# Three reduced-precision passes, a GpSimd power and new orders in a graph and attention kernel

**Profile.** How to read it: one execution, slowest core, us unless ns; L and a number is a source line. 1 busy time by engine, 2 the same in 40 slices (tenths; PEclk the granted TensorE clock), 3 DMA queues, 4 the chain that set the end, 5 groups by cost and what they waited for, 6 DMA issues and landing times.

```text
span 213.9 us, 4045 instructions; the slowest of 8 cores (211.8 to 213.9 us)
## 1 busy us (share of the span) xinstructions
PE 200.1 (94%) x1355; PEld 118.6 (55%) x1355; DVE 155.0 (72%) x441; ACT 111.7 (52%) x235; POOL 41.6 (19%) x41
## 2 busy tenths in 40 slices
PE   5699799999999999999999999999999999999970
PEld 2244244655346556486555775757677776576440
DVE  2459983493868782679868888898778686996744
ACT  8932121243771348923359745799484679442111
POOL 3004330010000000300000307560596920000000
PEclk9999999999999999999999999999799999999996
DMA  5999999999999997860000000000000000000000
GB/s 130 300 306 323 338 339 327 264 327 338 345 333 327 308 286 238 221 228 18 3 0 2 0 9 12 5 0 0 3 0 3 2 3 0 3 3 15 0 0 12
DMA packets 10564, 28.72 MB, mean 134 GB/s; under 512 B 1200, under 2 KB 2096, under 8 KB 10544
## 3 DMA queue, kind: packets, MB, share of 16 engines
q1 hardware_dynamic: 10544, 28.46, 41.9%
HBM read 28.19 MB, written 0.26 MB: 133 GB/s over the span
## 4 chain that ended last, share of the span: by engine, by line
PE 77%; DVE 10%; DMA 5%; issue 3%; ACT 2%; SPq 2%; DVEq 0%; ACTq 0%
PE bank_A L1342 21%; PE bank_O L1455 6%; DMA strips<-adj_rows 5%; PE bank_S L1421 4%; PE bank_E L1356 4%; PE bank_A L1442 3%; PE bank_E L1442 3%; PE bank_O L1471 3%; PE bank_S L1442 2%; PE bank_A L1421 2%; PE bank_M L1421 2%; PE bank_M L1372 2%; DVE probs L803 2%; PE bank_M L1364 2%; PE bank_M L1455 1%
## 5 line engine op out<-in xcount | busy, mean ns | idle before, releaser
L1342 PE MATMUL bank_A<-blocks,xn 128*128 128x512 f32 x128 | 61.0, 599 | 1.7 <-DVE xn L922 1.7
L1342 PEld LDWEIGHTS bank_A<-blocks,xn 128*128 128x128 f32 x128 | 22.7, 190 | 23.0 <-issue 22.2
L803 POOL TENSOR_TENSOR probs<-probs 128x768 f32<-128x768 f32 (+3 forms) x12 | 18.5, 1550 | 86.8 <-PE bank_O L1455 86.2
L994 DVE TENSOR_REDUCE chunk_max<-bank_S 128x1 f32<-128x512 f32 (+1 forms) x39 | 24.4, 625 | 9.4 <-PE bank_S L1421 9.1
L1421 PE MATMUL bank_S<-keys,queries 96*128 96x512 f32 (+1 forms) x39 | 19.0, 486 | 0.0
L945 DVE CUSTOM_DVE_ANT_0 strips<-strips,blocks 128x512 f32<-128x512 f32 (+3 forms) x24 | 14.3, 605 | 2.9 <-DMA strips<-adj_rows 2.6
L803 POOL TENSOR_TENSOR blocks<-blocks 128x1024 f32<-128x1024 f32 x6 | 14.2, 2379 | 9.4 <-PE bank_O L1455 8.8
L1310 PE MATMUL bank_S<-ident_bf 128*128 128x512 bf16 x48 | 13.2, 419 | 2.2 <-POOL ident_bf L865 2.2
L1225 ACT ACTIVATE keys<-bank_S 32x512 fp32r<-32x512 f32 x24 | 14.1, 589 | 1.4 <-PE bank_S L1393 1.0
L994 DVE TENSOR_REDUCE chunk_max<-bank_A 128x1 f32<-128x512 f32 (+1 forms) x20 | 12.4, 630 | 2.6 <-PE bank_A L1421 2.4
L945 DVE CUSTOM_DVE_ANT_0 probs<-probs,blocks 128x512 f32<-128x512 f32 (+3 forms) x16 | 11.7, 757 | 1.3 <-DMA probs<-adj_rows 1.2
(11 more groups left out here) (291 smaller groups left out, 415.4 us busy)
## 6 DMA issues: line engine op xcount, KB each, us to landing
blocks<-adj_turned SPq DMA_DIRECT2D x32, 512.0 KB, 13.8
strips<-adj_rows SPq DMA_DIRECT2D x12, 256.0 KB, 13.3
probs<-adj_rows SPq DMA_DIRECT2D x12, 256.0 KB, 14.3
strips<-adj_diagonal SPq DMA_DIRECT2D x3, 640.0 KB, 7.9
x<-x_tokens SPq DMA_DIRECT2D x4, 256.0 KB, 10.1
pack<-weights SPq DMA_DIRECT2D x1, 837.5 KB, 17.5
probs<-adj_diagonal SPq DMA_DIRECT2D x1, 640.0 KB, 14.7
pack<-weights SPq DMA_DIRECT2D x1, 320.0 KB, 11.7
```

Of the source, the lines that this page charges most:

```text
L803: last = engine.tensor_tensor(total, total, prob_view(other, strip, many), ALU.add)
L994: dve.reduce_max(chunk_max[:, g, 2 * h + half, c:c + 1], bank_of("chunk", i)[:, 0:cols], AX).then_inc(s["cmax"], 1)
L1342: last = pe.matmul(bank[:], xn[:, first + j, :], blocks[:, n % BLOCK_RING, j, :], start=i == 0 and j == 0, stop=i == BLOCKS - 1 and j == B ...
```

**Starting point.**

| what | value |
|---|---|
| time, median of 3 runs | 215.69 us (214.73 to 216.01) |
| the profiled execution's own time | 215.65 us |
| its span, slowest core | 213.9 us (cores 211.8 to 213.9) |
| granted TensorE clock, this core | 0.984 |
| DMA | 28.72 MB |

**Computes.**

```python
x = x + gnn(layernorm(x), adj)      # adj: 2048 x 2048, x: 2048 x 128
x = x + ffn(layernorm(x))           # causal attention over all 2048 tokens

def gnn(x, adj):
    neighbor = adj @ x
    edge = einsum('ij,ji->i', adj, adj)[:, None]
    return concatenate((x, neighbor, edge), axis=1) @ weight + bias

def ffn(x):                          # 4 heads of 32 columns, 4 experts of queries
    sx = einsum('bsh,ndh->bnsd', x, hl_w) + hl_b
    q, k, v = products of sx with wq[head, expert], wk[head], wv[head]
    qkv = softmax(q @ k.T * 32 ** 0.5 + causal) @ v
    mixed = qkv of the experts, weighed by a softmax gate
    fx = layernorm(mixed + resid) * ln_g + ln_b          # over 32 columns
    hx = relu(fx @ fc1.T + fc1_b) @ fc2.T + fc2_b        # zero where fx == 0
    fout = layernorm(hx + fx) * fnorm_g + fnorm_b
    return fout * softmax(fout @ fgate.T)                # one gate per head
```

**Change tried.** Pairs without an edge product (`SPLIT`, 12 of 32) are multiplied in three fp32r passes of high and low parts where they had f32 products. ScalarE writes the high part of the block, GpSimd the low part; the same is done once for each group of x but the last. A block's buffer is freed after the low part is made, no longer after the product. For the last half of the queries the two reciprocal square roots are a GpSimd power, and the transposed rows are read by VectorE. The weights that are block-diagonal are loaded compact and spread out by ScalarE, buffers of the tail are carved out of finished ones, part of the row of ones comes by a DMA, and the ranks of the scheduler and some of its modelled times are new.

```diff
-                  ("hl", P), ("k", P), ("v", P), ("q", NE * P), ("gate", ...), ..., ("fc1", P), ("fc2", P),
-                  ("centre", P), ("centre_g", P), ...
+                  ("hl", P), ("gate", ...), ("gate_0", ...), ("gate_1", ...),
+                  ("centre_g", P), ...
+BY_HEAD = ("k", "v", "q", "fc1", "fc2", "centre")
+SPLIT = [n for n, (g, first) in enumerate(LOADS) if first // GT < g]
+PARTS_RING = 2
+LOW_VECTOR = frozenset()
+def freed(n):
+    return low_of(n) if n in SPLIT else acc_of(n)
...
-MB = 3.5
+MB = 3.3
...
+    for q in range(NG - 1):
+        add(("x_high", q), "ACT", 0.62, [("xn", q), ("xn_b", q)])
+        add(("x_low", q), "POOL", 1.5, [("x_high", q)], shared=True)
+    for k, n in enumerate(SPLIT):
+        after = [("block", n)] + ([acc_of(SPLIT[k - PARTS_RING])] if k >= PARTS_RING else [])
+        after += [("key_ones", NH - 1)] + ([("a_high", SPLIT[k - 1])] if k else [])
+        add(("a_high", n), "ACT", 1.0, after)
...
+            add(low_of(n), "POOL", 2.4, [("a_high", n)] + ([low_of(SPLIT[k - 1])] if k else []), shared=True)
...
-        add(acc_of(n), "PE", (8 * GW, 0.02), after, claim=...)
+        if n in SPLIT:
+            after += [low_of(n), ("x_low", first // GT)]
+        add(acc_of(n), "PE", ((6 if n in SPLIT else 8) * GW, 0.02), after, claim=...)
...
+        whole = sb("whole", [P, N_BY_HEAD, P])
+        x_parts = sb("x_parts", [P, 2, (NG - 1) * GT, H], F32R)
+        a_part = sb("a_part", [P, BLOCK_TILES, GW], F32R)
...
+        def parts_of(k):
+            if k % PARTS_RING:
+                return keys[:, 0:2, GW * LATE:S], keys[:, 2:4, GW * LATE:S]
+            return queries[:, LATE].rearrange("p (a h) i e q -> p a (h i e q)", a=2), a_part[:]
...
+                elif kind == "a_low":                                       # GpSimd
+                    pool.tensor_tensor(low, blocks[:, n % BLOCK_RING, :, :], high.bitcast(F32), ALU.subtract)
+                elif kind in ("power1", "power2"):
+                    pool.tensor_tensor(fin[f]["rstd"][:, k, 0:NH], fin[f][before][:], minus_half[:], ALU.pow)
...
+                        if f:                                               # VectorE, var1 and var2
+                            dve.tensor_scalar(t[kind][:], t["sum"][:, k, :], 1.0 / D, FFN_EPS, ALU.mult, ALU.add)
+                    elif kind == "fxT_v":
+                        dve.tensor_scalar(t["fxT"][:], bank_of("fx_turn", f)[:, 0:P], w["ln_g_col"], w["ln_b_col"], ALU.mult, ALU.add)
...
+                elif kind == "expand":                                      # ScalarE
+                    for h in range(NH):
+                        rows = slice(D * h, D * h + D)
+                        last = act.activation(whole[rows, :, rows], compact()[rows], ACT.Copy)
+                elif kind == "a_high":
+                    act.activation(parts_of(k)[0], blocks[:, n % BLOCK_RING, :, :], ACT.Copy)
...
                     for j in range(BLOCK_TILES):                            # TensorE, acc
+                        if n in SPLIT:
+                            high, low = (part[:, j] for part in parts_of(SPLIT.index(n)))
+                            pe.matmul(bank[:], x_parts[:, 0, first + j, :], high, start=opens, stop=False)
+                            pe.matmul(bank[:], x_parts[:, 0, first + j, :], low, start=False, stop=False)
+                            last = pe.matmul(bank[:], x_parts[:, 1, first + j, :], high, start=False, stop=closes)
+                        else:
+                            last = pe.matmul(bank[:], xn[:, first + j, :], blocks[:, n % BLOCK_RING, j, :], ...)
```

More of the change, by code:

```diff
@@ L54 @@
 PACK_FIRST = PACK["hl"][0]
+BY_HEAD = ("k", "v", "q", "fc1", "fc2", "centre")
+BY_HEAD_AT = dict(zip(BY_HEAD, (0, 1, 2, NE + 2, NE + 3, NE + 4)))
+N_BY_HEAD = NE + 5
 BACK = H + NH * NH
@@ L203 @@
[L203 to L208, removed]
@@ L228 @@
[L228 to L233, removed]
+    "fxT_v": (1, 1, 1, 251.62), "power1": (1, 1, 1, -424.39), "power2": (1, 1, 1, -273.14),
@@ new lines @@
+    "a_high": (1, 381.4, 3.01, -25.39), "a_low": (1, 163.79, 95.69, 103.54), "a_low_v": (1, 1, 1, 1),
+    "x_high": (-163.38, -19.56, -98.14, 1), "x_low": (125.35, 231.91, 570.63, 1), "late_ones": (-416.01, 1, 1, 1),
+    "expand": (-104.61, 1, 1, 1), "warm": (418.08, -301.19, 174.04, -135.84),
+    "key_ones": (-83.15, -240.96, -160.3, -226.01), "masks": (86.29, 1, 1, 1),
+    "stats1": (576.48, 187.78, 275.62, 115.47), "rstd": (-49.73, 271.26, 482.41, -421.28),
+    "refine": (-44.38, -69.25, 15.25, -106.83), "xn": (15.33, -349.04, -38.32, -20.91),
@@ new lines @@
+    "xn_b": (395.4, -471.42, -317.74, -249.16), "bias": (290.38, 75.68, -295.51, 123.19),
+    "turn": (641.49, -1436.82, -66.74, -65.05), "xnT": (144.84, 77.21, 100.09, -721.11),
+    "zero": (-217.58, 726.25, -144, -386.71), "cols": (-38.61, -38.6, -94.63, 136.92),
+    "edge_sum": (39.44, 45.15, 745.5, -27.93), "nbr": (387.42, -76.02, -24.5, -74.37),
+    "base": (396.74, 2418.22, -23.85, 121.4), "edge_w": (-33.26, -84.6, 157.34, 102.29),
[4 rows of a table added]
+    "features": (-112.36, -53.48, 17.97, 283.69), "sxT": (-122.54, 97.91, 260.17, -229.4),
@@ new lines @@
+    "keys": (-224.03, -422.79, -167.61, 33.79), "queries": (64.76, 280.04, -287.1, 353.57),
+    "hi_k": (299.82, 267.94, 94.58, 147.95), "lo_k": (763.18, -2326.75, 742.48, 353.83),
+    "hi_q": (578.22, 180.12, 286.91, -231.43), "lo_q": (353.67, -1374.26, 77.63, -203.31),
+    "values": (50.5, -57.05, 124.33, 1102.77), "v": (182.25, -91.35, -483.56, 208.64),
+    "own": (262.04, 348.44, -114.7, 306.41), "own_back": (-84.69, -335.02, 128.55, 46.66),
+    "acc": (-34.12, 109.28, 451.59, 1549.38), "edge": (-285.23, -153.82, -691.19, -271.23),
@@ new lines @@
+    "col_sum": (41, -54.23, 117.86, -562.62), "chunk": (-152.7, -555.58, 274.62, -69.65),
+    "cmax": (612.45, -156.2, 215.16, -48.38), "row_max": (318.75, 102.54, -60.63, -131.67),
+    "turn_max": (-159.69, 229.3, 54.38, -136.18), "max_rows": (491.06, -284.96, 714.47, -134.25),
+    "scores": (325.35, 552.98, -96.8, -178.63), "exp": (-204.93, 123.2, 114.51, 166.37),
+    "pv": (230.94, -527.82, 138.12, -28.03), "add_pair": (380.29, 264.21, 75.75, -29.39),
+    "add_quad": (-240.26, 233.37, -227.37, 32.56), "pair_v": (-494.18, -52.25, -241.1, -320.27),
@@ new lines @@
+    "quad_v": (286.45, 322.72, -9.28, 201.51), "sums": (75.8, -363.6, 268.7, 136.66),
+    "row_sums": (-1105.01, 213.02, -55.55, 21.04), "early": (44.42, 147.28, 151.58, 332),
+    "sum_turn": (-37.39, 46.21, -12.53, -31.28), "logits": (-9.34, 316.03, 35.02, 237.72),
+    "mix_turn": (116.16, 425.7, 230.98, -31.13), "gate_shift": (-212.37, 502.95, -216.52, 62.45),
+    "gate_exp": (-26.91, 200.74, -288.56, 114.27), "shared": (-125.98, -278.91, -39.84, -122.4),
[3 rows of a table added]
+    "fxT": (139.98, -695.35, 6.59, 80.84), "nonzero": (169.28, 321.01, -284.99, -687.4),
[4 rows of a table added]
@@ new lines @@
+    "out_exp": (-167.35, -34.27, -71.46, 663.28), "result": (153.21, 171.74, -39.92, -198.77),
+    "store": (-625.76, -87.41, 40.56, 605.08), "turn_over": (3050.9, 224.34, -54.33, 231.85),
+    "resid": (-90.59, -192.54, -40.01, 705.64), "fc_m": (-82.19, -240.53, -144.36, -174.56),
+    "back_x": (159.45, 517.18, -97.04, 287.71), "back_y": (285.99, 253.47, -19.36, 194.15),
+    "back_g": (-136.49, 931.22, 162.24, 288.14), "sum2": (544.01, -84.72, 141.9, -235.28),
+    "refine2": (-247.98, -212.92, 394.05, -100.45), "out_max": (-4.35, -8.12, -75.37, -412.59),
@@ L234 @@
+    "kept": (-81.9, -162.14, 412.63, -119.13), "weigh": (-121.02, -135.08, -0.41, 351.71),
+    "centre_g": (166.71, 109.98, -165.03, 163.44), "gate_g": (130.21, -43.57, 147.68, -97.91),
+    "gate_c": (-113.84, 218.53, -87.2, 223.08), "gate_cg": (354.57, -202.64, 393.28, -60.62),
 }
@@ L236 @@
 BUMPS = {
[L237 to L241, removed]
@@ L242 @@
-    ("chunk", 51): -920.2, ("chunk", 54): -400.8, ("chunk", 66): -62.8, ("chunk", 67): -1336.4,
-    ("scores", 15): 5641.9, ("scores", 30): 156.3, ("scores", 31): 147.6, ("exp", 46): -10.1, ("scores", 68): 0.3,
-    ("exp", 78): -90.7, ("add_pair", 0): -36.0, ("pv", 12): 239.3, ("back_g", 0): 15.6, ("rstd2", 1): 8.8,
+    ("masks",): 208.4, ("xn2_b", 0): 28.2, ("xn2T", 0): 12.8, ("lo_k", 0, 1): 107.5, ("edge_w", 2): 81.0,
+    ("xn2_b", 2): 93.4, ("queries", 2): 2.6, ("lo_k", 2, 1): -84.3, ("xnT", 3): 26.9, ("rstd", 7): -79.0,
@@ new lines @@
+    ("xn2T", 3): -43.8, ("queries", 3): -284.2, ("lo_k", 3, 1): 30.4, ("lo_q", 3, 1): 53.6, ("hi_k", 3, 3): 1483.8,
+    ("a_high", 31): 53.3, ("acc", 3, 5): 146.7, ("edge", 0, 3): 224.1, ("edge", 0, 4): 25.1, ("edge", 0, 12): -81.0,
+    ("edge", 1, 4): -57.0, ("cmax", 13): 142.6, ("row_max", 1, 1): 93.9, ("chunk", 28): 240.4, ("cmax", 33): 48.3,
+    ("chunk", 37): 1546.9, ("cmax", 37): -62.3, ("chunk", 39): 151.7, ("chunk", 42): 167.1, ("chunk", 46): 152.0,
```

(130 more changed lines are left out.)

161 lines of the change are left out of this document (85 added, 76 removed), and 22 rows, old and new, of the table RANKS.

**Effect.** New time over old: 0.9935, so faster.

| what | before | changed |
|---|---|---|
| median, first measurement, 20 runs each | 215.9 us | 214.54 us |
| ratio, with its 95% interval | | 0.9935 (0.9919 to 0.9952) |
| median, second measurement, 13 and 10 runs | 216.69 us | 215.98 us |
| ratio, with its 95% interval | | 0.9965 (0.9934 to 0.9996) |

The change makes the kernel faster by 0.65%, or 1.4 us, in the first measurement and by 0.35%, or 0.7 us, in the second. Forecast were 5.3 us.

What follows compares the result with a forecast made beforehand. The prediction took TensorE to bound the stretch where the passes act; 4.4 us from the passes plus 0.9 us from the tail made 5.3 us, 215.7 to 210.4 us. Predicted was 210.3 us, range 207.0 to 213.8 us.

Steps and rivals of the forecast that it cites:

- the three passes: Split pairs on TensorE: six fp32r passes take 1.3 us against 1.74 us in f32, 0.44 us less a pair, 4.4 us on the path.
- the tail: End of the kernel: two roots at 0.4 us less each and turned rows read on VectorE, 0.9 us saved.
- ten split pairs: Of twelve split pairs, ten fall among the 49 records from 80 us on; the two earlier ones hide behind loads.
- a mask: 256-column mask and 512-column fp32r chunk on TensorE: 0.35 us together, giving 0.23 us at most for 512 columns.
- the hand-over: In a split pair on TensorE: six passes at most 1.38 us, taken as 1.3 us with the hand-over left out.
- The new orders and the smaller weights: Orders on all engines and smaller weight transfer: nothing net; first half follows the loads, added ScalarE and GpSimd work fills idle time.
- The two last roots: At the end: 0.8 us for VectorE step, small GpSimd power and two hand-overs against 1.23 us, 0.4 us less, twice.
- the rows read by VectorE: At the end: reading the turned rows on VectorE saves 0.1 us of ScalarE's 0.46 us.
- TensorE bounds the stretch: Where the passes act: TensorE busy nearly without a gap from 60 us to attention's end, loads over by about 97 us.
- The strongest way to the other side: Twelve GpSimd subtractions, 29 us, stall VectorE for half of that; chunk maxima fall behind TensorE: 217.5 us; slower by over 1%: 0.06.

**Why the prediction was wrong.**

The forecast was 210.3 us (its own sum, 215.7 less 5.3, is 210.4); the range began at 207.0 and ended at 213.8 us, and the kernel took 214.54 us. The direction held. The main cause of the small gain: the new instruction orders, counted as nothing, cost 2.6 us where they are put on the kernel before alone (219.32 against 216.69 us, ratio 1.0121), and that takes back most of the 3 us or so that the three passes give. Two smaller terms were wrong as well: the passes save less, and the tail saves nothing. The three passes in the old order were not run, so what the orders cost with the passes in them is known by the sum alone.

Point by point:

1. *The three passes take 4.4 us off the path: 0.44 us for each of ten split pairs.* The mechanism was right and the size a third too large: 0.32 us a pair. One f32 product put back in place of the passes made 219.02 us of it, 2.9 to 3.5 us more than the changed kernel by the ratios. A pass takes 0.233 us from start to start, and six of them 1.40 us, with 0.09 us more at the head behind other work. The forecast's 0.23 us a pass came out, though it takes some 0.12 us off for a mask that its rows do not show by itself. Its 1.38 us for six was thus nearly right; the forecast then left the hand-over out and took 1.3 us. The sum of TensorE's start-to-start times (each record up to its end or the next start, fillers left out) is 182.3 us with f32 pairs and 178.4 us with the passes: 3.9 us over twelve pairs, 0.32 us a pair, and 3.2 us for the ten that count.

2. *The new orders and the smaller weights come to nothing net.* This is the step that failed most: the orders alone cost 2.6 us. Three things in the traces go with it; none was tried by itself.
   - The same products take longer on TensorE. The sum above is 181.0 us on a core of the kernel before and 182.3 us on one with the new orders, both at the full clock until the tail. The built order goes from whole products into those with 32 output columns (`pv`, `sums`, `col_sum`) 32 times, against 27. On the core of the new orders at clock 0.992:

```profile
131.85 0.36 PE L1583 MATMUL bank_M<-keys,queries 96*128 96x256 f32 x1
132.15 1.07 PE L1617 MATMUL bank_O<-probs,v_all 128*32 128x256 f32 x16
133.15 0.50 PE L1583 MATMUL bank_A<-keys,queries 96*128 96x512 f32 x1
...
138.47 0.37 PE L1583 MATMUL bank_A<-keys,queries 96*128 96x256 f32 x1
138.68 1.10 PE L1555 MATMUL bank_A<-sxT,pack 128*128 128x512 f32 x2
```

   Behind a chunk of 256 columns the 32-column products begin after 0.30 us (131.85 to 132.15), where a whole product begins after 0.21 us (138.47 to 138.68): 0.09 us more. The 16 products of 32 columns start in fours. By their single records the fours begin 0.240, 0.216 and 0.215 us apart, and the last one takes 0.330 us to the next chunk, 1.00 us in all where four times 0.216 us would be 0.86: 0.14 us more. That makes about 0.23 us for a way there and back, and by this estimate five more of them are some 1.1 us of the 1.3 us that the sum shows. The Trainium skill, page TensorEngine Tiling (Array Packing), section Key Properties, states that changing the tiling mode drains TensorE. The rows agree with it: about 0.09 us is lost on the way in and 0.14 us between there and the next whole product.
   - TensorE waits more while the adjacency matrix is loaded. Two windows of a core with the new orders, then the same two of a core of the kernel before, both at 2.4 GHz there:

```profile
40.00:57.00 17.00, 15.79 (x71) 9.05 (x70) 10.58 (x42) 6.88 (x17) 0.73 (x2) 1.00 0.98 318
57.00:80.00 23.00, 22.31 (x105) 11.19 (x105) 18.59 (x57) 9.37 (x21) 0.00 (x0) 1.00 1.01 324
...
40.00:57.00 17.00, 16.62 (x71) 8.44 (x70) 12.80 (x49) 8.63 (x22) 1.06 (x2) 1.00 0.98 318
57.00:80.00 23.00, 23.00 (x105) 12.29 (x104) 17.22 (x53) 10.32 (x21) 0.00 (x0) 1.00 0.96 322
```

   The first number behind the length is TensorE's busy time: it was idle for 1.9 us from 40 to 80 us with the new orders and for 0.4 us before; on the changed kernel's core 7 it was 1.1 us. On the five cores of the new orders that kept 2.4 GHz there it was 1.7 to 2.7 us, on the same cores of the kernel before 0.5 to 0.8 us. How much of it reaches the end is open.
   - More cores fall to 1.2 GHz, the lower of the two levels. In the second measurement 34% of the core runs of the kernel before and 57% of those of the changed kernel have a mean granted clock below 0.989; on the slowest core it is 0.985 and 0.976 in the median. Cores at 0.989 or more take 213.3 and 211.5 us, 1.8 us less; the slowest of the eight cores take 214.9 and 214.1 us, only 0.8 us less. So about 1.0 us of what a core with the full clock gains is lost again in the slowest. With the new orders on the kernel before the mean clock is 0.978, against 0.990. In the one profiled execution of each, leaving out the tail, the kernel before has a stretch at 1.2 GHz on one core of eight (at 149 us), the changed kernel on six (beginning at 8 us, at 46 to 47 us or, on four of them, at 146 to 150 us) and the new orders alone on seven (all beginning at 8 to 11 us, three also at 150 to 154 us). With f32 products in the otherwise complete change it was five cores, none beyond 20 us, so the stretch around 150 us does not come with the order every time.

   Windows of the changed kernel's core 6 (PE, PEld, DVE, ACT and POOL busy us, then the granted clock, DMA share, GB/s), and of core 7 below:

```profile
core 6: us, PE busy (x) PEld busy (x) DVE busy (x) ACT busy (x) POOL busy (x), PEclk, DMA share, GB/s
40.00:50.00 10.00, 8.13 (x27) 4.29 (x26) 6.21 (x29) 4.14 (x11) 0.73 (x2) 0.87 0.98 313
...
150.00:160.00 10.00, 10.00 (x83) 6.15 (x82) 6.77 (x15) 5.64 (x13) 5.72 (x3) 0.84 0.00 0
```

```profile
40.00:50.00 10.00, 10.00 (x40) 5.11 (x39) 7.61 (x34) 5.64 (x15) 1.24 (x2) 1.00 1.02 306
...
150.00:160.00 10.00, 10.00 (x101) 6.39 (x99) 7.48 (x18) 6.05 (x14) 8.69 (x5) 1.00 0.01 2
```

   Core 6 was idle for 1.9 us between 40 and 50 us, while loads ran at 313 GB/s, and its clock was at the lower level, 1.2 GHz, for a part of the same stretch (0.87 in the mean); core 7 was never idle there and kept 2.4 GHz. In the two windows core 6 issued 27 records against 40, in part for its idle time, and 83 against 101. For the second one, around 150 us, no such idle time shows (9.67 and 9.68 us busy ahead of it on the two cores), and its cause stays open.

3. *The two last roots save 0.4 us each, the rows read by VectorE 0.1 us.* Missed: the 0.8 us for a VectorE step, the power and two hand-overs came from no row. The power takes 1.02 us on GpSimd where a small time was assumed, although GpSimd's subtraction of 16 columns takes only 0.30 us; so a root is 1.31 and 1.29 us against 1.23 us. VectorE's 0.41 us against ScalarE's 0.46 us is all that the rows give. The tail is 0.1 us longer by its rows, not 0.9 us shorter. With the roots put back on ScalarE and VectorE the kernel took 214.69 us, ratio 0.9896 (0.9832 to 0.9961), which shows no gain of the power and is too coarse for a tenth.

4. *TensorE bounds the stretch.* True from f32 products down to three passes; not beyond. With the third pass left out TensorE had 4.0 us less to do (178.4 to 174.4 us), and the kernel still took 215.21 us, only 0.5 to 1.1 us less than with three passes by the ratios. Between 40 and 190 us TensorE was then idle for 5.9 us against 1.5 us, 2.1 us of it once for the transposed rows from ScalarE and 1.3 us once for a chunk maximum of VectorE. So in the new order the other engines are just in time for three passes.

5. *The strongest way to the other side was that the GpSimd subtractions stall VectorE, 217.5 us.* It did not come. With the subtraction cut from 1024 to 16 columns the kernel took 214.40 us, ratio 0.9890 (0.9824 to 0.9956), 1.0 to 1.6 us less than the changed kernel by the middle values, with intervals that overlap. TensorE's idle time between 40 and 190 us stayed as it was, 1.4 against 1.5 us. So the subtractions may cost 1 to 1.6 us, not the several that the 217.5 us needed.

The sum by the experiments: 2.6 us for the new orders, then 3.3 us less from 219.32 to 215.98 us for the passes with all the rest, makes 0.7 us less than 216.69 us, as it must, since the three were timed beside each other. The run with the new orders alone also keeps the old lengths of the early steps (its first pair of tiles begins at 9.7 us, the changed kernel's at 8.4 us), so a part of its 2.6 us may lie there. The run with f32 products in the otherwise complete change has the new lengths and is 2.3 us slower than the kernel before (219.02 against 216.76 us), nearly the same. That run also makes the low parts and has the spread weights, so these show no cost beyond that of the orders, within intervals of 0.7 and 1.1 us to either side.

**What to carry to other kernels.**

Price a reduced-precision pass by start-to-start times of such passes in the trace, hand-over included, and a new instruction by a row of the same operation: another small one on the same engine took 0.30 us here where the power took 1.02 us. When a change brings a new instruction order, the order is a term of the sum with a sign of its own: put it alone on the old kernel. On a kernel that is timed by the slowest of eight cores, compare the granted clocks of all cores in many runs: a core with the full clock can gain more than twice what the kernel gains (1.8 against 0.7 us here).

**What the runs showed of the hardware.**

- A GpSimd power of 128x4 f32 takes 1.02 us, where a subtraction of 128x16 takes 0.25 to 0.30 us and one of 128x1024 2.45 us. So the power's time is not that of any small GpSimd operation; other widths of it were not run.
- A 512-column fp32r pass takes 0.233 us from start to start. A pair in f32 (four records of 512 columns, 1.74 us), counted as eight passes, is 0.22 us a pass. Three passes for four therefore save less than a quarter.
- A way from whole to 32-column products and back costs about 0.23 us, by estimate from the rows above.
- In the same program and execution, cores at mean clocks of 0.997 and 0.966 took 209.9 and 215.5 us.
